# A fused attention kernel's first stage: VectorE operands moved to PSUM, x transposed two chunks ahead, first head's q and k loaded inside the stage

## The chip, the cores and the metric

The kernel runs on one core of a Trainium2 chip. A core has TensorE (PE in the profile), VectorE (DVE), ScalarE (ACT), GpSimd (POOL) and SyncE (SP), which here does nothing but issue DMA transfers. The engines run their own instruction queues in order and wait for each other by semaphores. The metric is device time in microseconds of one execution, lower is better.

## The reference, cut to what matters

```python
mod = (silu(c) @ wmod).reshape(1, 6, 1, -1)             # sa, ca, ga, sb, cb, gb
h = layernorm(x) * (1 + ca) + sa                        # x: 1 x 4096 x 256
q, k, v = split(h @ w_qkv + b_qkv, 3)                   # 16 heads of 16
q = elu(q) + 1;  k = elu(k) + 1
rot_q = apply_rope(q);  rot_k = apply_rope(k)           # pairs turned by cos and sin of the position
attn = (rot_q @ rot_k.T) / (q @ k.T)
x = x + ga * ((attn @ v) @ w_out + b_out)
h = layernorm(x) * (1 + cb) + sb
x = x + gb * two_layers_of_window_attention_and_mlp(h)
```

The change lies in the lines up to `rot_k`, and in the first loads for `attn`.

## The kernel before

`build` runs stages one after another, each a block whose five queues start together and end together. `project_qkv` is the first stage, `ratio_attention` the second, and `close_attention`, `window_attention` and `gated_mlp` follow.

`project_qkv` handles the 4096 rows of x in 8 chunks of 512. Each engine has a `turn(i)` that writes its order out by hand; semaphores tie the turns together. For a chunk, PE transposes x into `ps_x` (`turn_x`) and ACT copies it to `xT` (`keep_x`). POOL adds the two halves (`sum_x`), PE makes the mean from them, DVE subtracts it (`centre`), ACT squares, POOL adds (`sum_squares`), PE makes the variance, ACT takes logarithm and exponential (`rstd`), and DVE multiplies (`norm`, into `hT`). PE then projects q and k in four tiles of 128 rows into `ps_q[:, 0:2]`, and v into `ps_x`. For each tile ACT writes `grown` (Exp) and `pos` (Relu), DVE joins them (`combine`, into `fg`), PE swaps pairs of rows into `ps_q[:, 2:4]`, and DVE makes the rotated tile: `times_cos` into `t1`, `times_sin` into `fg`, `add_rotated`. Both the plain and the rotated tiles are then split into three bf16 parts whose sum is the f32 value: ACT writes `p1`, a subtraction leaves the rest (`rest_plain` on POOL, `rest_rot` on DVE), ACT writes `p2`, POOL writes `p3` (`part3`). SP stores the parts to `qk_parts` in HBM.

`ratio_attention` goes through 16 heads with 8 bodies each (128 bodies of 512 queries). In a body PE makes denominators (`den`, from `kf` and `qf`), ACT and POOL turn them into squared reciprocal square roots `y`, PE makes numerators (from `kr` and `qr`), DVE multiplies, PE multiplies by v (`values`). `kf` and `kr` hold a head's keys in four pieces, loaded by SP from `qk_parts`; one semaphore counts both. In the kernel before, these loads begin when the second stage begins.

Of the kernel before, what the change touches and what calls it, by code (L numbers as in the profile page):

```python
# [10 lines left out]
ds = bass.ds  # L11
# [84 lines left out]
def project_qkv(nc, a, c, s, later, xT, v_all, parts):  # L96


    with ExitStack() as t:
# [3 lines left out]
        QK = 2 * DH  # L103
        PLAIN, ROT = 0, 1
# [43 lines left out]
        def _(sp):  # L148
# [33 lines left out]
            sp.dma_start(c.bout[:], a["L0_attn_b_out"].rearrange("(m p) -> p m", p=P), allow_slow_non_contiguous=True).then_inc(s["bout_loaded"], 16)  # L182
# [9 lines left out]
            sp.wait_ge(s["bout_loaded"], 16)  # L192
# [5 lines left out]
        def _(pool):  # L198
# [14 lines left out]
            def rest_plain(i, g):  # L213
                if there(i):
# [3 lines left out]
                    f = fg[:, i % 2, PLAIN, 2 * g:2 * g + 2]  # L218
                    nc.gpsimd.tensor_tensor(f, f, p1[:, PLAIN, 2 * g:2 * g + 2], ALU.subtract).then_inc(s["rest_plain"], 1)

            def part3(i, kind, g):
                if there(i):
# [4 lines left out]
                    nc.gpsimd.tensor_tensor(p3[:, kind, 2 * g:2 * g + 2], fg[:, i % 2, kind, 2 * g:2 * g + 2], p2[:, kind, 2 * g:2 * g + 2],  # L227
                                            ALU.subtract).then_inc(s[f"part3_{NAME[kind]}"], 1)

            def turn(i):  # L230
                part3(i - 1, PLAIN, 1)
                sum_x(i + 1)
                part3(i - 1, ROT, 0)
                part3(i - 1, ROT, 1)
                sum_squares(i + 1)
                rest_plain(i, 0)
                rest_plain(i, 1)
                part3(i, PLAIN, 0)

            for i in range(-1, NC + 1):  # L240
                turn(i)
# [5 lines left out]
        def _(pe):  # L247
            def turn_x(i):
                if there(i):
                    pe.wait_ge(s[f"x_loaded{i % 2}"], 16 * (i // 2 + 1))  # L250
                    if i >= 2:
                        pe.wait_ge(s["v_kept"], i - 1)
                    for m in range(DH):
                        for tb in range(TB):
                            mm = nc.tensor.transpose(ps_x[:, m, tb * P:(tb + 1) * P], xn[:, i % 2, tb, m * P:(m + 1) * P], c.ident[:])
# [9 lines left out]
            def variance(i):  # L265
                if there(i):
                    pe.wait_ge(s["sqsum_ready"], i + 1)
                    if i:
                        pe.wait_ge(s["ln_done"], i)
                    if i == 2:  # L270
                        pe.wait_ge(s["mod_rest_kept"], 1)
# [10 lines left out]
            def project(i, m):  # L282
                if there(i):
                    pe.wait_ge(s["h_ready"], i + 1)
                    if i or m >= 2:
                        pe.wait_ge(s["pos_ready"], QK * i + m - 1)
                    for k in range(DH):
                        mm = nc.tensor.matmul(ps_q[:, m % 2, :], w[:, k, m * P:(m + 1) * P], hT[:, i % 2, k, :],
# [3 lines left out]
            def swap_pairs(i, m):  # L292
                if there(i):
                    pe.wait_ge(s["plain_ready"], QK * i + m + 1)
                    if i or m >= 2:
                        pe.wait_ge(s["sin_done"], QK * i + m - 1)
                    nc.tensor.matmul(ps_q[:, 2 + m % 2, :], swap[:], fg[:, i % 2, PLAIN, m, :], start=True, stop=True).then_inc(s["rot_psum"], 1)

            def project_v(i):
                if there(i):  # L300
# [10 lines left out]
            def turn(i):  # L311
                project(i, 0)
                project(i, 1)
                if i == 1:
                    pe.wait_ge(s["wmod_rest_loaded"], 16)
                    pe.wait_ge(s["ln_done"], 2)
                    modulate(range(2, 6), ps_s[:, 1, :]).then_inc(s["mod_rest_done"], 1)
                turn_x(i + 1)
                swap_pairs(i, 0)
                project(i, 2)  # L320
                mean(i + 1)
                swap_pairs(i, 1)
                project(i, 3)
                swap_pairs(i, 2)
                variance(i + 1)
                swap_pairs(i, 3)
                project_v(i)
# [6 lines left out]
            pe.wait_ge(s["silu_done"], 1)  # L334
# [3 lines left out]
            pe.wait_ge(s["mod_kept"], 2)  # L338
            pe.wait_ge(s["shift_ready"], 1)
# [6 lines left out]
            mm.then_inc(s["bias_done"], 1)  # L346
            pe.wait_ge(s["w_scaled0"], 1)
            pe.wait_ge(s["w_scaled1"], 1)
            pe.wait_ge(s["bias_kept"], 2)
            for i in range(0, NC + 1):  # L350
# [3 lines left out]
        def _(act):  # L354
# [17 lines left out]
            def deviation(i):  # L372
                if there(i):
                    act.wait_ge(s["ln_done"], i + 1)
                    if i:
                        act.wait_ge(s["h_ready"], i)
                    nc.scalar.activation(rstd[:], lnv[:], ACT.Exp, scale=-0.5).then_inc(s["rstd_ready"], 1)

            def grow(i, m):
                if there(i):  # L380
# [3 lines left out]
                    nc.scalar.activation(grown[:, m % 2, :], ps_q[:, m % 2, :], ACT.Exp, bias=c.bqkv[:, m:m + 1]).then_inc(s["grown_ready"], 1)  # L384

            def positive(i, m):
                if there(i):
                    nc.scalar.activation(pos[:, m % 2, :], ps_q[:, m % 2, :], ACT.Relu, bias=c.bqkv[:, m:m + 1]).then_inc(s["pos_ready"], 1)

            def part1(i, kind, g):  # L390
                if there(i):
# [6 lines left out]
                    nc.scalar.activation(p1[:, kind, 2 * g:2 * g + 2], fg[:, i % 2, kind, 2 * g:2 * g + 2], ACT.Copy)\  # L398
                      .then_inc(s[f"part1_{NAME[kind]}"], 1)

            def part2(i, kind, g):
                if there(i):
# [3 lines left out]
                    nc.scalar.activation(p2[:, kind, 2 * g:2 * g + 2], fg[:, i % 2, kind, 2 * g:2 * g + 2], ACT.Copy)\  # L406
                      .then_inc(s[f"part2_{NAME[kind]}"], 1)

            def turn(i):
                part1(i - 1, ROT, 1)  # L410
                grow(i, 0)
                positive(i, 0)
                grow(i, 1)
                keep_x(i + 1)
                positive(i, 1)
                part2(i - 1, ROT, 1)
                grow(i, 2)
                positive(i, 2)
                part1(i, PLAIN, 0)
                square(i + 1)  # L420
                grow(i, 3)
                positive(i, 3)
                part1(i, ROT, 0)
                logarithm(i + 1)
                part1(i, PLAIN, 1)
                deviation(i + 1)
                part2(i, PLAIN, 0)
                part2(i, ROT, 0)
                part2(i, PLAIN, 1)

# [10 lines left out]
            act.wait_ge(s["bias_kept"], 2)  # L441
            for i in range(0, NC + 1):
# [3 lines left out]
        def _(dve):  # L446
# [9 lines left out]
            def norm(i):  # L456
                if there(i):
                    dve.wait_ge(s["rstd_ready"], i + 1)
                    dve.wait_ge(s["cen_ready"], i + 1)
                    if i >= 2:  # L460
                        dve.wait_ge(s["v_psum"], i - 1)
                    nc.vector.tensor_tensor(hT[:, i % 2], cen[:], bcast(rstd[:], 1, DH), ALU.mult).then_inc(s["h_ready"], 1)

            def combine(i, m):
                if there(i):
                    dve.wait_ge(s["grown_ready"], QK * i + m + 1)
                    dve.wait_ge(s["pos_ready"], QK * i + m + 1)
# [1341 lines left out]
```

## Time and profile before

| what | value |
|---|---|
| median of 3 runs | 4794.53 us (4793.36 to 4798.05) |
| the profiled execution | 4794.25 us |
| its span, first to last instruction | 4792.4 us |
| mean granted TensorE clock in it | 0.979 of full speed |

The profiled execution lies 0.28 us under the median. Times in the rows below are in us from the start of the span, durations marked as mean in ns. "Busy" is the time in which an engine worked on an instruction, waits inside the instruction included. "Idle before" is what an engine waited ahead of an instruction, with what ended the wait behind the arrow.

### The profile page before, as it was taken

The numbers are of one execution on the slowest core, as the hardware profiler recorded it, in microseconds if no ns is written. First come the engines' busy times: TensorE is split into PE (matmuls) and PEld (weight loads), VectorE is DVE, ScalarE is ACT, GpSimd is POOL, SyncE is SP. The second block draws the span as 40 slices with busy tenths as digits, with TensorE's granted clock in tenths as the row PEclk, the third lists the DMA queues.
The fourth block names the chain that finished last, engine by engine and source line by source line (L and its number), as shares of the span: only waits on it lengthen the run. The fifth ranks groups of instructions, "written<-read, shape, count | busy, mean of one in ns | idle before, by whom it ended". The sixth has DMA issues, their size and how long they took to land. (4 is left out here: it accounts for less than half of the span.)

```text
span 4792.4 us, 146584 instructions
## 1 busy us (share of the span) xinstructions
PE 4517.2 (94%) x49556; PEld 2228.4 (46%) x49556; DVE 3861.5 (81%) x5638; ACT 3424.6 (71%) x4607; POOL 3141.6 (66%) x2078
## 2 busy tenths in 40 slices
PE   7689999999999999999999998599998989999899
PEld 4334444444444444444444443267775436777543
DVE  6889999999999999999999997566664236666433
ACT  5589999999999999999999996255553225555422
POOL 5789999999999999999999996122221112222110
PEclk9899999999999999999999999899999999999999
DMA  4401001001100110100001001300000000000000
GB/s 143 161 28 30 22 21 30 28 16 30 28 22 24 29 28 16 29 28 19 26 28 30 16 27 58 136 4 4 4 4 18 0 24 4 4 4 4 0 13 22
DMA packets 136781, 139.09 MB, mean 29 GB/s; under 512 B 43352, under 2 KB 103936, under 8 KB 136704
## 3 DMA queue, kind: packets, MB, share of 16 engines
q1 hardware_dynamic: 136704, 138.27, 9.6%
q8 instruction: 23, 0.38, 0.0%
q14 instruction: 54, 0.44, 0.0%
HBM read 92.05 MB, written 46.14 MB: 29 GB/s over the span
## 5 line engine op out<-in xcount | busy, mean ns | idle before, releaser
L711 POOL TENSOR_TENSOR y<-y 128x1024 f32<-128x1024 f32 x1408 | 2620.1, 1894 | 76.6 <-ACT y L804 76.0
L840 DVE TENSOR_TENSOR wt<-ps_n,y 128x512 f32<-128x512 f32 x4096 | 2607.7, 685 | 53.3 <-PE ps_n L729 30.0
L804 ACT ACTIVATE y<-ps_d 128x1024 f32<-128x1024 f32 x2048 | 1990.7, 1031 | 192.8 <-PE ps_d L729 113.6
L729 PE MATMUL ps_n<-qr,kr 96*32 96x512 bf16 x16384 | 1435.1, 380 | 0.0
L729 PE MATMUL ps_d<-qf,kf 96*32 96x512 bf16 x16416 | 1253.4, 379 | 7.7 <-DMA kr<-qk_parts 6.0
L747 PE MATMUL ps_o<-wt,v_pair 128*32 128x512 f32 x8200 | 1068.8, 594 | 6.5 <-DVE wt L840 0.5
L729 PEld LDWEIGHTS ps_n<-qr,kr 96*32 96x32 bf16 x16384 | 443.5, 95 | 795.3 <-DVE wt L840 531.3
L729 PEld LDWEIGHTS ps_d<-qf,kf 96*32 96x32 bf16 x16416 | 445.3, 96 | 595.7 <-issue 229.6
L812 ACT ACTIVATE y<-y 128x1024 f32<-128x1024 f32 x640 | 681.4, 1065 | 0.0
L1326 ACT ACTIVATE wa_pr<-wa_sm,wa_mn 128x256 f32<-128x256 f32 x512 | 254.2, 497 | 323.6 <-DVE wa_mn L1409 323.6
L1153 POOL TENSOR_TENSOR wa_u<-wa_u,wa_vs 128x256 f32<-128x256 f32 x64 | 46.6, 729 | 659.5 <-DVE wa_vs L1377 659.5
L1196 PE MATMUL wa_ps_p<-w_qkv_l,wa_hst 128*128 128x512 f32 x768 | 370.7, 620 | 15.0 <-POOL wa_hst L1139 15.0
L747 PEld LDWEIGHTS ps_o<-wt,v_pair 128*32 128x32 f32 x8200 | 246.8, 111 | 198.4 <-DVE osb L828 63.3
L1698 DVE SCALAR_TENSOR_TENSOR mlp_hm<-mlp_ps_a,b,mlp_ge 128x512 f32<-128x512 f32 x96 | 71.9, 749 | 323.2 <-PE mlp_ps_a L1581 315.2
L1659 ACT ACTIVATE mlp_ge<-mlp_ps_g,b 128x512 f32<-128x512 f32 x96 | 65.9, 687 | 338.5 <-PE mlp_ps_g L1581 338.5
L1534 POOL TENSOR_TENSOR mlp_sqsum<-mlp_sq 128x512 f32<-128x512 f32 x16 | 20.3, 1268 | 373.3 <-ACT mlp_sq L1636 373.3
L1237 PEld LDWEIGHTS wa_ps_ov<-wa_vv,wa_pT 128*128 128x128 f32 x2048 | 243.3, 192 | 30.8 <-issue 30.8
L1237 PE MATMUL wa_ps_ov<-wa_vv,wa_pT 128*128 (+1 forms) x2048 | 242.8, 272 | 1.1 <-issue 1.1
L1196 PEld LDWEIGHTS wa_ps_p<-w_qkv_l,wa_hst 128*128 128x128 f32 x768 | 137.9, 193 | 186.0 <-issue 186.0
L1581 PE MATMUL mlp_ps_g<-mlp_hn,w 128*128 128x512 f32 (+1 forms) x384 | 186.2, 608 | 7.5 <-DVE mlp_hn L1689 7.5
L1333 ACT ACTIVATE wa_pT<-wa_ps_t 128x1024 f32<-128x1024 f32 x128 | 131.1, 1025 | 86.7 <-PE wa_ps_t L1223 86.7
L1404 DVE TENSOR_TENSOR wa_sm<-wa_ps_sc,wa_masks 128x1024 f32<-128x1024 f32 x128 | 156.0, 1219 | 43.7 <-PE wa_ps_sc L1214 43.6
(155 smaller groups left out, 4064.2 us busy)
## 6 DMA issues: line engine op xcount, KB each, us to landing
qk_parts<-p SPq DMA_DIRECT2D x48, 512.0 KB, 3.4
value_groups<-osb SPq DMA_DIRECT2D x512, 32.0 KB, 1.6
og<-value_groups SPq DMA_DIRECT2D x32, 512.0 KB, 7.2
qf<-qk_parts SPq DMA_DIRECT2D x128, 48.0 KB
qr<-qk_parts SPq DMA_DIRECT2D x128, 48.0 KB
kf<-qk_parts SPq DMA_DIRECT2D x64, 96.0 KB
kr<-qk_parts SPq DMA_DIRECT2D x64, 96.0 KB
xn<-in_L_attn_x SPq DMA_DIRECT2D x8, 512.0 KB, 4.8
```

Of the source, the lines that this page charges most:

```text
L711: nc.gpsimd.tensor_tensor(y[:, r], y[:, r], y[:, r], ALU.mult).then_inc(sq_pool, 1)
L729: mm = nc.tensor.matmul(out[COLS * g:COLS * (g + 1)], stationary[:, at + COLS * g:at + COLS * (g + 1)], moving, start=True, stop=True)
L747: nc.tensor.matmul(ps_o[32 * g:32 * g + 32, :], v_pair[:, tile, :], wt[:, tile % WRING, :], start=(quad == 0), stop=(quad == QUADS - 1)).t ...
L804: nc.scalar.activation(y[:, u % YRING], ps_d[:, u % 2], ACT.Abs_reciprocal_sqrt).then_inc(rsqrt_done, 1)
L812: nc.scalar.activation(y[:, q % YRING], y[:, q % YRING], ACT.Square).then_inc(sq_act, 1)
L840: nc.vector.tensor_tensor(wt[:, tile % WRING, :], ps_n[:, tile % NRING, :], y[:, u % YRING, tile % 2, :], ALU.mult).then_inc(w_ready, 1)
L1196: mm = nc.tensor.matmul(ps_p[:, n, :], hst[:, par, k, :], w[:, k, n * INNER:(n + 1) * INNER], start=(k == 0), stop=(k == DH - 1))
L1237: mm = nc.tensor.matmul(ps_o[:, h // 2, (h % 2) * FD:(h % 2 + 1) * FD], pT[:, g, r * 2 + xx, slot, :], vv[:, ds(at[slot] + h * FD, FD)], s ...
L1326: nc.scalar.activation(pr[:, g, hh, :], sm[:, g, hh, :], ACT.Exp, bias=mn[:, g, hh:hh + 1], scale=-1.0, accum_out=den[:, par, h:h + 1]).th ...
L1333: nc.scalar.activation(pT[:, g].rearrange("p h s n -> p (h s n)"), ps_t[:].rearrange("p a n -> p (a n)"), ACT.Copy)\
L1404: nc.vector.tensor_tensor(sm[:, g].rearrange("p (r x) n -> p r x n", r=2), ps_s[:].rearrange("p r (x n) -> p r x n", x=2), bcast(bcast(mas ...
L1581: return nc.tensor.matmul((ps_g if n else ps_a)[at:at + size, x % 2, :], w1[:, k, n * HID + lo:n * HID + lo + size], hn[:, par, k, :], sta ...
```

## The change

In `project_qkv` the operands and the order change:

- DVE instructions that read two SBUF tensors now read one from SBUF and one from PSUM, except `times_cos`. `combine` takes `ps_q` and `grown`; ACT makes `grown` with a Relu from PSUM and then an Exp in place, and `pos` is gone. `times_sin` and `add_rotated` work in place in `ps_q[:, 2:4]`, where the rotated tile stays until `rest_rot` has subtracted its first part; only the rest goes to SBUF (`rest`). `rstd` is written to `ps_s[:, 1]` in PSUM, and `norm` reads it there.
- A swap of pairs for the second half of the tiles therefore waits for `rest_rot` of the first half. `hT` has one buffer instead of two.
- x is loaded three chunks ahead and transposed two ahead; `project(i + 1, 0)` and `(i + 1, 1)` stand at the end of turn i.
- SP loads the first three pieces of the first head's keys and both of its q buffers after chunks 2, 4 and 6, having waited for the stores that they read.

In `ratio_attention` `kf` and `kr` have a semaphore each, so a numerator waits for its own piece; at a head's end the loads of `kf` and `kr` are issued in a staggered order; the dummy `values` stands behind two `den` instead of ahead of them; the memset of `wt` covers half of it.

```diff
+class HeadBuffers:
+    def load(self, sp, dst, f, of_k, row, col, n, done):
+        rows = self.parts[:, 2 * (2 * f + of_k):2 * (2 * f + of_k) + 2].rearrange("t m p n -> t (m p) n")
+        at = 0
+        for i, group in enumerate((3, 2, 1)):
...
+            sp.dma_start(dst[at:at + group * E], src).then_inc(done, 16)
+            at += group * E
...
             for i in range(NC):
-                load_x(i + 2)
+                load_x(i + 3)
...
                 store(i, 2, ROT)
+                if i >= 2 and i % 2 == 0:
+                    for n in range(NPART):
+                        for name in NAME:
+                            sp.wait_ge(s[f"stored{n + 1}_{name}"], 16 * i)
+                    head_buffers.load_kf(sp, 0, i // 2 - 1)
+                    head_buffers.load_kr(sp, 0, i // 2 - 1)
+                    if i <= 4:
+                        head_buffers.load_q(sp, 0, (i // 2 - 1) * CH, i // 2 - 1)
...
             def swap_pairs(i, m):
-                        pe.wait_ge(s["sin_done"], QK * i + m - 1)
+                        pe.wait_ge(s["rest_rot"], 2 * i + m // 2)
...
             def deviation(i):
-                    nc.scalar.activation(rstd[:], lnv[:], ACT.Exp, scale=-0.5).then_inc(s["rstd_ready"], 1)
+                    nc.scalar.activation(ps_s[:, 1, :], lnv[:], ACT.Exp, scale=-0.5).then_inc(s["rstd_ready"], 1)
...
             def norm(i):
-                    nc.vector.tensor_tensor(hT[:, i % 2], cen[:], bcast(rstd[:], 1, DH), ALU.mult).then_inc(s["h_ready"], 1)
+                    nc.vector.tensor_tensor(hT[:], cen[:], bcast(ps_s[:, 1, :], 1, DH), ALU.mult).then_inc(s["h_ready"], 1)
...
             def combine(i, m):
-                    nc.vector.scalar_tensor_tensor(out=fg[:, i % 2, PLAIN, m, :], in0=grown[:, m % 2, :], scalar=1.0, in1=pos[:, m % 2, :],
-                                                   op0=ALU.min, op1=ALU.add).then_inc(s["plain_ready"], 1)
+                    nc.vector.scalar_tensor_tensor(out=fg[:, i % 2, m, :], in0=ps_q[:, m % 2, :], scalar=b_plus[:, m:m + 1],
+                                                   in1=grown[:, m % 2, :], op0=ALU.add, op1=ALU.max).then_inc(s["plain_ready"], 1)
...
-                    nc.vector.tensor_tensor(f, f, t1[:], ALU.add).then_inc(s["rot_ready"], 1)
+                    nc.vector.tensor_tensor(ps_q[:, 2:4], ps_q[:, 2:4], t1[:], ALU.add).then_inc(s["rot_ready"], 1)
...
-                    nc.vector.tensor_tensor(f, f, p1[:, ROT, 2 * g:2 * g + 2], ALU.subtract).then_inc(s["rest_rot"], 1)
+                    nc.vector.tensor_tensor(rest[:, 2 * g:2 * g + 2], ps_q[:, 2:4], p1[:, ROT, 2 * g:2 * g + 2], ALU.subtract).then_inc(s["rest_rot"], 1)
...
-            def numerator(nt, slot, tile):
+            def numerator(nt, k_ready, slot, tile):
+                if tile % (2 * KUNITS) == 0:
+                    pe.wait_ge(kr_loaded[tile // (2 * KUNITS)], k_ready)
```

On DVE, in the middle of the first stage, the row from one `norm` to the next of the kernel before begins as follows (`hT` is the result of `norm`, `fg` the f32 tiles, `t` and `p` stand for `t1` and `p1`):

```order
L462 TENSOR_TENSOR hT<-cen,rstd 128x1024
L486 TENSOR_TENSOR fg<-ps_q,sin 128x512
L494 TENSOR_TENSOR fg<-fg,t 128x1024
L507 TENSOR_TENSOR v_all<-ps_x,bv 128x1024
L470 SCALAR_TENSOR_TENSOR fg<-grown,pos 128x512
L500 TENSOR_TENSOR fg<-fg,p 128x1024
L486 TENSOR_TENSOR fg<-ps_q,sin 128x512
L470 SCALAR_TENSOR_TENSOR fg<-grown,pos 128x512
L477 TENSOR_TENSOR t<-fg,cos 128x1024
L453 TENSOR_TENSOR cen<-xT,ps_s 128x1024
```

At the same place the changed kernel has these:

```order
L528 TENSOR_TENSOR hT<-cen,ps_s 128x1024
L542 TENSOR_TENSOR t<-fg,cos 128x1024
L549 TENSOR_TENSOR ps_q<-ps_q,sin 128x512 x2
L556 TENSOR_TENSOR ps_q<-ps_q,t 128x1024
L535 SCALAR_TENSOR_TENSOR fg<-ps_q,b_plus,grown 128x512
L563 TENSOR_TENSOR rest<-ps_q,p 128x1024
L535 SCALAR_TENSOR_TENSOR fg<-ps_q,b_plus,grown 128x512
L519 TENSOR_TENSOR cen<-xT,ps_s 128x1024
L542 TENSOR_TENSOR t<-fg,cos 128x1024
```

Behind `norm` there now stand `times_cos`, two `times_sin` and `add_rotated` of the chunk in hand ahead of the first `combine` of the next, and each row but `t<-fg,cos` has a `ps_` tile among its inputs.

On PE, the second stage began with the dummy product into `ps_o`, and its first row waits for q and for both memsets:

```order
L784 MATMUL ps_o<-wt,v_pair 32x512 [waits q_loaded0,cleared]
L784 MATMUL ps_o<-wt,v_pair 32x512 x3
L729 MATMUL ps_d<-qf,kf 32x512 [waits k_loaded0]
L729 MATMUL ps_d<-qf,kf 32x512 x15
L729 MATMUL ps_d<-qf,kf 32x512 [waits rsqrt_done]
```

It now begins with the first sixteen products of `den`:

```order
L781 MATMUL ps_d<-qf,kf 32x512 [waits kf_loaded0,q_loaded0]
L781 MATMUL ps_d<-qf,kf 32x512 x15
L839 MATMUL ps_o<-wt,v_pair 32x512 [waits cleared]
L839 MATMUL ps_o<-wt,v_pair 32x512 x3
L781 MATMUL ps_d<-qf,kf 32x512 [waits rsqrt_done]
```

The dummy product moved behind two `den`, and only it waits for the memsets.

## Rows read from the trace of the kernel before

**Rows 1.** The page's first line.
```profile
span 4792.4 us, 146584 instructions
```

**Rows 2.** Stage one, norms 2 to 7: window, length, busy time (instructions) per engine, clock, DMA.
```profile
76.70:200.10 123.40, 96.48 (x258) 47.80 (x258) 116.47 (x86) 79.90 (x101) 100.73 (x41) 0.91 0.51 167
```

**Rows 3.** DVE by line, stage one (0 to 240 us): busy us, mean ns, idle before.
```profile
L470 DVE SCALAR_TENSOR_TENSOR fg<-grown,pos 128x512 f32<-128x512 f32 x32 | 35.2, 1100 | 14.1 <-ACT grown L384 7.2 <-ACT pos L388 6.9
L494 DVE TENSOR_TENSOR fg<-fg,t 128x1024 f32<-128x1024 f32 x16 | 34.5, 2158 | 0.3
L477 DVE TENSOR_TENSOR t<-fg,cos 128x1024 f32<-128x1024 f32 x16 | 34.1, 2130 | 0.6
L462 DVE TENSOR_TENSOR hT<-cen,rstd 128x1024 f32<-128x1024 f32 x8 | 23.0, 2877 | 0.2 <-ACT rstd L377 0.2
L486 DVE TENSOR_TENSOR fg<-ps_q,sin 128x512 f32<-128x512 f32 x32 | 21.9, 683 | 5.6 <-PE ps_q L297 5.1
L500 DVE TENSOR_TENSOR fg<-fg,p 128x1024 f32<-128x1024 f32 x16 | 21.4, 1335 | 0.0
L507 DVE TENSOR_TENSOR v_all<-ps_x,bv 128x1024 f32<-128x1024 f32 x8 | 9.7, 1212 | 0.9 <-PE ps_x L307 0.9
```

**Rows 4.** Timeline of DVE and of POOL around 110 us: start, duration, instruction.
```profile
109.68 0.69 DVE L470 SCALAR_TENSOR_TENSOR fg<-grown,pos 128x512 f32<-128x512 f32 x1 [1.20 <-ACT grown L384]
113.23 3.04 DVE L477 TENSOR_TENSOR t<-fg,cos 128x1024 f32<-128x1024 f32 x1
...
112.61 5.65 POOL L227 TENSOR_TENSOR p<-fg,p 128x1024 bf16<-128x1024 f32 x2
```

**Rows 5.** POOL's subtraction `rest_plain` in stage one: ns min/median/max.
```profile
L219 POOL TENSOR_TENSOR fg<-fg,p x16: 2122/2948/3109, 41.7 to 223.2; 128x1024 f32<-128x1024 f32 x16
```

**Rows 6.** Timeline of PE, chunks 0 and 1: two weight loads in sequence, v, transposes.
```profile
51.02 0.19 PEld L288 LDWEIGHTS ps_q<-hT,w_qkv 128*128 128x128 f32 x1 [0.24 <-issue]
51.45 0.19 PEld L288 LDWEIGHTS ps_q<-hT,w_qkv 128*128 128x128 f32 x1 [0.24 <-issue]
...
43.63 3.62 PE L307 MATMUL ps_x<-w_qkv,hT 128*128 128x256 f32 x16
...
56.66 1.07 PE L255 MATMUL ps_x<-ident,xn 128*128 128x128 f32 x8
```

**Rows 7.** Timeline of all engines at the second stage's start.
```profile
240.04 3.51 POOL L704 MEMSET wt<- 128x4096 f32 x1 [3.93 <-POOLq L99]
243.49 0.95 POOL L705 MEMSET v_pair<- 128x1024 f32 x1
244.16 1.88 SPq L640 DMA_DIRECT2D kf<-qk_parts  x3
246.11 1.94 PE L784 MATMUL ps_o<-wt,v_pair 128*32 128x512 f32 x8 [18.34 <-DMA qr<-qk_parts]
252.38 1.90 PE L729 MATMUL ps_d<-qf,kf 96*32 96x512 bf16 x16 [4.33 <-DMA kr<-qk_parts]
254.63 1.96 PE L729 MATMUL ps_d<-qf,kf 96*32 96x512 bf16 x16 [0.36 <-ACT y L804]
257.25 0.69 DVE L840 TENSOR_TENSOR wt<-ps_n,y 128x512 f32<-128x512 f32 x1 [25.19 <-PE ps_n L729]
258.41 1.05 PE L729 MATMUL ps_d<-qf,kf 96*32 96x512 bf16 x8 [1.39 <-DMA kr<-qk_parts]
```

**Rows 8.** Waits, 400 to 2900 us (second stage): total us, times, longest us.
```profile
PEld ps_d L729 <- DMA kr<-qk_parts: 3.2, 7, 1.0
```

**Rows 9.** DMA issues, 75 to 210 us: count, size, median us to landing.
```profile
qk_parts<-p SPq DMA_DIRECT2D x33, 512.0 KB, 3.9
```

**Rows 10.** Timeline of PE, two neighbouring groups of tiles in the second stage.
```profile
758.55 0.61 PE L729 MATMUL ps_d<-qf,kf 96*32 96x512 bf16 x8
758.99 0.39 PE L729 MATMUL ps_n<-qr,kr 96*32 96x512 bf16 x4
...
761.14 0.61 PE L729 MATMUL ps_d<-qf,kf 96*32 96x512 bf16 x8
761.57 0.39 PE L729 MATMUL ps_n<-qr,kr 96*32 96x512 bf16 x4
```

More of the change, by code:

```diff
@@ L252, in turn_x @@
                         pe.wait_ge(s["v_kept"], i - 1)
+                    if i:
+                        pe.wait_ge(s["xT_kept"], i)
                     for m in range(DH):
@@ L349, in _ @@
             pe.wait_ge(s["bias_kept"], 2)
-            for i in range(0, NC + 1):
+            project(0, 0)
+            project(0, 1)
+            for i in range(NC):
                 turn(i)
@@ L383, in grow, with take @@
                         act.wait_ge(s["plain_ready"], QK * i + m - 1)
-                    nc.scalar.activation(grown[:, m % 2, :], ps_q[:, m % 2, :], ACT.Exp, bias=c.bqkv[:, m:m + 1]).then_inc(s["grown_ready"], 1)
-            def positive(i, m):
+                    nc.scalar.activation(grown[:, m % 2, :], ps_q[:, m % 2, :], ACT.Relu, bias=minus_b[:, m:m + 1], scale=-1.0)\
+                      .then_inc(s["low_ready"], 1)
+            def grow(i, m):
                 if there(i):
-                    nc.scalar.activation(pos[:, m % 2, :], ps_q[:, m % 2, :], ACT.Relu, bias=c.bqkv[:, m:m + 1]).then_inc(s["pos_ready"], 1)
+                    act.wait_ge(s["low_ready"], QK * i + m + 1)
+                    nc.scalar.activation(grown[:, m % 2, :], grown[:, m % 2, :], ACT.Exp, scale=-1.0).then_inc(s["grown_ready"], 1)
+            def take(i, kind, g):
+                if kind == PLAIN:
+                    return fg[:, i % 2, 2 * g:2 * g + 2]
+                return rest[:, 2 * g:2 * g + 2]
             def part1(i, kind, g):
@@ L440, in _ @@
             nc.scalar.activation(w[:, 1, :], w[:, 1, :], ACT.Copy, scale=c.mod[:, 1, 1:2]).then_inc(s["w_scaled1"], 1)
-            act.wait_ge(s["bias_kept"], 2)
-            for i in range(0, NC + 1):
+            keep_x(1)
+            act.wait_ge(s["bias_kept"], 3)
+            low(0, 0)
+            grow(0, 0)
+            low(0, 1)
+            grow(0, 1)
+            low(0, 2)
+            grow(0, 2)
+            square(1)
+            for i in range(NC):
                 turn(i)
@@ L545, in turn @@
                 add_rotated(i, 0)
-                times_sin(i, 2)
-                combine(i, 3)
-                times_cos(i, 1)
-                rest_rot(i, 0)
-                norm(i + 1)
-                times_sin(i, 3)
+                combine(i, 3)
+                keep_v(i)
+                rest_rot(i, 0)
+                if i == 1:
+                    keep_rest()
+                norm(i + 1)
+                times_cos(i, 1)
+                times_sin(i, 2)
             dve.wait_ge(s["silu_exp"], 1)
@@ L778, in body @@
                     values((quad - 1) % QUADS)
-            pe.wait_ge(cleared, 2)
             pe.wait_ge(q_loaded[0], LOADS)
-            for g in range(GROUPS):
-                nc.tensor.matmul(ps_o[32 * g:32 * g + 32, :], v_pair[:, 0, :], wt[:, 0, :], start=True, stop=False)
             for u in range(AHEAD):
+                if u == 2:
+                    pe.wait_ge(cleared, 2)
+                    for g in range(GROUPS):
+                        nc.tensor.matmul(ps_o[32 * g:32 * g + 32, :], v_pair[:, 0, :], wt[:, WRING - 1, :], start=True, stop=False)
                 if u >= 2:
                     pe.wait_ge(rsqrt_done, u - 1 + RS0)
-                den(0, u, LOADS)
+                den(0, u, K_LOADS)
             with pe.Fori(0, BODIES // 2) as i:
```

263 lines of the change are left out of this document (136 added, 127 removed).

## The prediction

> **What bounds the kernel now.** The change touches only the first 300 us of a span of 4792.4 us [rows 1] and the loads at each head's end, so I read the busy time of the stages first. Between the second and the eighth `norm` stage one repeats every 123.40 / 5 = 24.68 us, and DVE is busy 116.47 of the 123.40 us: 23.3 per chunk, against 20.1 on POOL, 19.3 on PE and 16.0 on ACT [rows 2]. DVE sets the pace.
>
> Then the DVE groups by line, to see whether it works or waits in that time [rows 3]. Two shapes occur. With 512 columns, `times_sin`, which reads PSUM and SBUF, takes 683 ns, and `combine`, which reads two SBUF tensors, takes 1100. With 1024 columns, `keep_v` (PSUM and SBUF) takes 1212 ns; `add_rotated`, `times_cos` and `norm`, each of two SBUF tensors, take 2158, 2130 and 2877. The timeline shows that this is waiting: one `combine` takes 0.69 us, and a `times_cos` that started 0.62 us into two POOL instructions took 3.04 [rows 4]. POOL pays as well: `rest_plain` takes 2.12 us at best and 2.95 in the median [rows 5]. So a two-SBUF-tensor DVE instruction and a POOL one don't run side by side, while a DVE instruction with a PSUM operand keeps its length.
>
> The Trainium skill says the same as a rule (page "SBUF — State Buffer", section "Who interferes with whom"): a VectorE instruction with two SBUF inputs contends with a GpSimd instruction that reads SBUF, one with at most one SBUF input doesn't. By this rule the sum below stands; without it the third rival holds.
>
> **Stage one, removed.** The groups that lose their second SBUF tensor give back what lies above the clean length, 0.683 us for 512 columns and 1.212 for 1024 [rows 3]:
> - `combine`, 32 of them: 35.2 - 32 x 0.683 = 13.3 us
> - `add_rotated`, 16: 34.5 - 16 x 1.212 = 15.1
> - `norm`, 8: 23.0 - 8 x 1.212 = 13.3
> - `rest_rot`, 16: 21.4 - 16 x 1.212 = 2.0
>
> The sum is 43.7 us. `times_cos` keeps two SBUF tensors and its excess, 34.1 - 16 x 1.212 = 14.7.
>
> Whether an in-place operation in PSUM costs more no row shows, since no DVE instruction of before writes there. The nearest rows (`times_sin` reads PSUM at 683 ns, `combine` SBUF alone at 0.69 us [rows 3, 4]) give a difference of zero, which I take. As the upper end I take 0.2 us for each of the six that write PSUM in a chunk, 8 x 6 x 0.2 = 10 us; a gain from it is not excluded, but is hidden in the rows' 0.01.
>
> A rule that speaks against the change: the page "VectorE: DVE Perf Modes" of the Trainium skill (section "The TRN2 errata — SBUF-src ops pay a fixed extra latency per instruction") gives a PSUM source 120 fixed cycles and an SBUF source 58. By an estimate from that page the 9 instructions per chunk that move would pay 62 cycles at 0.96 GHz, 65 ns each, 4.6 us in all. The trace shows no such difference between the two lines just named, so the sum goes without it.
>
> **Stage one, moved.** The first `combine` of a chunk waited 7.2 us in all for ACT's `grown` [rows 3], because the projection that feeds it starts behind `norm` and DVE had only 3 instructions to cover it. Now `times_cos`, two `times_sin` and `add_rotated` stand there: 1.2 + 2 x 0.68 + 1.2 = 3.8 us, against four passes of PE at 0.43 (weight loads follow each other at 51.02 and 51.45 [rows 6]), a Relu and an Exp of 0.68 each: 3.1 us. That covers it. Of the 7.2 I count 5, since new waits come in (below): x two chunks ahead makes ACT's copy and POOL's sum early rather than late. Bounds 0 and 7.2.
>
> **Is another engine next?** Per chunk, at clean lengths: DVE 23.3 - 43.7 / 8 = 17.8 us. ACT has as many instructions as before, 16.0. POOL's eight take at most 8 x 2.12 = 17.0 [rows 5]. PE has 28 passes of 512 columns at 0.43, v at 3.62, transposes at 1.07 [rows 6]: 16.7 at full clock. All four lie between 16.0 and 17.8, so none takes the whole gain back, but any late link shows at once. With 1.4 us of idle time per chunk as before (24.68 - 23.3), less the part just covered, the period comes to 18 to 18.5 us.
>
> What waits newly: `swap_pairs` of tile 2 waits for `rest_rot` of the first half, behind it stand the last swaps, both projections of the next chunk and so ACT's next Relu. Its loop is swap 0.9, two `times_sin` 1.4, `add_rotated` 1.2, ACT's `p1` 1.1, `rest_rot` 1.2: 5.8 us, twice per chunk 11.6, under 18. On SP 6 or 12 head loads are put in after chunks 2, 4 and 6. Three take 1.88 us to issue [rows 7], so 3.8 to 7.5 us; behind them are the x of four chunks on (not needed for another chunk) and the stores of `p1`, whose buffer ACT needs again one chunk later. A store lands 3.9 us after its issue [rows 9]; 7.5 + 0.5 + 3.9 = 12 of 18 us, hidden unless stores land much later. Two tiny DVE instructions and PE's early transposes lie in the start-up.
>
> Stage one: 43.7 + 5 = 48.7 us less.
>
> **The second stage's start.** Now the first `den` waits until 252.38, the first DVE product starts at 257.25, 17.2 us after the stage's start at 240.04, and the second piece of keys costs another 1.39 at 258.41 [rows 7]. After: sixteen `den` products 1.90 run beside the memsets (half of 3.51, plus 0.95: 2.7); then the dummy product 1.94, sixteen more 1.96, and 0.66 from their end to the first DVE product: 7.3 us. Gain 17.2 - 7.3 + 1.4 = 11.3 us. Bounds: 9.9 if the second wait was covered anyway, 13 if the dummy product runs at twice the clock and the fill shortens too. The fourth piece is still loaded here (3.8 us of issue), and needed four groups of tiles into the first body.
>
> **Heads.** Waits of `den` for keys sum to 3.2 us over the rest of the stage [rows 8]. `kf` is now released by the last `den`, before the last numerator, and is loaded earlier. Gain 3, bounds 0 and 3.2. The extra wait per `kr` piece stands in PE's queue 4 x 128 times. Every second group of tiles already has such a wait for keys in its first `den`; of two neighbours these take 758.99 - 758.55 = 0.44 and 761.57 - 761.14 = 0.43 us [rows 10]. So it costs 0.01 us at most, some 5 us over all 512, and I take none.
>
> **Sum.** 48.7 + 11.3 + 3 = 63 us from the profiled 4794.25 us: **4731 us**. The median lies 0.28 above that execution, which is nothing here.
>
> **The rivals.**
> 1. A late link sets the period: stores that land at 7 us instead of 3.9, or PE at a granted clock of 0.8, where its 16.7 us become 20.9. The clock was 0.91 on average in this stretch [rows 2]. At 20.5 us a chunk, 7 periods x 2.2 = 15 us are lost: 4746. For it: all engines are close. Against: PE's idle time shrinks.
> 2. Everything hides: the period falls to 16.7, PE's. Then 7 x 1.6 = 11 us more are gained: 4720. For it: `times_cos` meets fewer POOL instructions when these are shorter.
> 3. The change doesn't do what it says: an instruction with one SBUF operand still waits for POOL. Then the 43.7 stay, only 5 + 11.3 + 3 are gained: 4775. Against it: `keep_v` at 1212 ns, though POOL is busy 100.7 of 123.4 us [rows 2, 3].
> 4. Slower: the wait on `kr` interrupts PE's stream in every quarter of a body. From 63 / 512 = 0.12 us each it eats the whole gain; at 0.2 us it costs 102 us: 4833. Against it: rows 10, which show 0.01.
>
> **How the numbers follow.** Chances: forecast 0.56 (its own range 4722 to 4740), rival 1 0.19, rival 2 0.13, rival 3 0.05, rival 4 0.04, and 0.03 for an outcome near zero from a partial rival 4. A measurement of this kernel can tell about 0.2%, 10 us, from no change. Faster: 0.56 + 0.19 + 0.13 + 0.05 = 0.93; same 0.03; slower 0.04. The range takes in rivals 1 and 2 with the bounds of PSUM writes and of the second stage's start: 4714 to 4757; outside remain rivals 3 and 4 and their tails.
>
> **What would show it.** Right: `norm` and `add_rotated` at about 1.2 us, `combine` at 0.7, `rest_plain` at a median near 2.1; norms 18 to 18.5 us apart; the second stage starting near 191 us and its first DVE product 7 to 8 us later; no waits for `kr` or `kf` after it; bodies as long as before. Wrong: PSUM-writing instructions above 0.9 or 1.4 us, PE or ACT waiting for `rest_rot` or for stores in every chunk, or longer gaps ahead of numerators in each body.

## The result, and the profile after

The changed kernel takes 4725.9 us in the median of 4 runs (4724.5 to 4731.38), the kernel before, on the same chip, 4796.29 (4 runs, 4793.36 to 4800.69). The ratio is 0.9855, with a 95% interval of 0.9838 to 0.9872. The profiled execution lost 67.9 us of span. Marks in the two traces divide that:

| from, to | before, us | after, us | difference | forecast |
|---|---|---|---|---|
| start to the second stage's start (POOL's first memset there) | 240.04 | 189.51 | -50.5 | -48.7 |
| from there to the first copy-out (`osb`) of the second stage | 24.26 | 12.87 | -11.4 | -11.3 |
| first to last copy-out, 128 bodies | 2695.76 | 2690.69 | -5.1 | -3 |
| the rest | 1832.33 | 1831.48 | -0.9 | 0 |

The page's first line, and the busy times in two windows of stage one: from the third `norm` to the eighth (five periods), and from there to the second stage. Columns as in [rows 2].

```profile
span 4724.5 us, 146715 instructions
68.50:155.90 87.40, 83.08 (x254) 44.39 (x252) 82.66 (x86) 78.56 (x101) 80.62 (x40) 1.00 0.71 232
155.90:189.50 33.60, 17.10 (x44) 8.26 (x44) 20.03 (x22) 18.55 (x22) 25.20 (x12) 0.77 0.67 227
```

The period is 87.40 / 5 = 17.48 us, 24.68 in [rows 2]. PE, POOL, DVE and ACT are busy 83, 81, 83 and 79 of 87 us, the waits of POOL and DVE for each other included: nothing has much room left. (These are the same five periods of the same norms that the prediction reads from [rows 2]; by count they run from the third to the eighth, not from the second.) PE's busy time per chunk fell from 19.3 to 16.6 us, at a granted clock of 1.00 (its upper level, 2.4 GHz, throughout), where it was 0.91 on average. The second row is the stage's end, where the last chunk runs out: none is busy for more than 25.2 of 33.6 us.

DVE by line, then POOL's splitting instructions by line, both up to 190 us; columns as in [rows 3]. Behind them one POOL line's ns min/median/max, which answers to [rows 5].

```profile
L542 DVE TENSOR_TENSOR t<-fg,cos 128x1024 f32<-128x1024 f32 x16 | 23.9, 1493 | 0.0
L535 DVE SCALAR_TENSOR_TENSOR fg<-ps_q,b_plus,grown 128x512 f32<-128x512 f32 x32 | 23.9, 746 | 9.8 <-ACT grown L441 9.7
L549 DVE TENSOR_TENSOR ps_q<-ps_q,sin 128x512 f32<-128x512 f32 x32 | 21.3, 692 | 4.2 <-PE ps_q L348 4.2
L556 DVE TENSOR_TENSOR ps_q<-ps_q,t 128x1024 f32<-128x1024 f32 x16 | 19.6, 1227 | 0.3
L563 DVE TENSOR_TENSOR rest<-ps_q,p 128x1024 f32<-128x1024 f32 x16 | 19.5, 1220 | 2.3 <-ACT p L456 2.2
L570 DVE TENSOR_TENSOR v_all<-ps_x,bv 128x1024 f32<-128x1024 f32 x8 | 9.8, 1223 | 2.2 <-PE ps_x L358 2.2
L528 DVE TENSOR_TENSOR hT<-cen,ps_s 128x1024 f32<-128x1024 f32 x8 | 9.7, 1214 | 3.6 <-ACT ps_s L428 3.6
```

```profile
L276 POOL TENSOR_TENSOR p<-fg,p 128x1024 bf16<-128x1024 f32 x16 | 40.1, 2521 | 0.6 <-ACT p L464 0.6
L267 POOL TENSOR_TENSOR fg<-fg,p 128x1024 f32<-128x1024 f32 x16 | 34.2, 2136 | 1.3 <-ACT p L456 1.3
L276 POOL TENSOR_TENSOR p<-rest,p 128x1024 bf16<-128x1024 f32 x16 | 34.1, 2131 | 5.1 <-DMA qk_parts<-p 5.1
...
L267 POOL TENSOR_TENSOR fg<-fg,p x16: 2119/2134/2149, 39.9 to 176.8; 128x1024 f32<-128x1024 f32 x16
```

Each DVE group that gave up its second SBUF tensor now runs at its clean length, except `combine`, which takes 746 ns where 683 were expected, and `rest_plain` on POOL takes 2.13 us, where [rows 5] had a median of 2.95. All 32 `combine` take between 735 and 752 ns, so this is the new form's own length and no waiting for POOL.

The timeline at the second stage's start answers to [rows 7]:

```profile
189.51 1.80 POOL L756 MEMSET wt<- 128x2048 f32 x1 [4.33 <-POOLq L136]
189.70 1.90 PE L781 MATMUL ps_d<-qf,kf 96*32 96x512 bf16 x16 [13.35 <-PEq L136]
192.26 1.94 PE L839 MATMUL ps_o<-wt,v_pair 128*32 128x512 f32 x8 [0.66 <-POOL v_pair L757]
193.96 1.93 PE L781 MATMUL ps_d<-qf,kf 96*32 96x512 bf16 x16
196.54 0.69 DVE L894 TENSOR_TENSOR wt<-ps_n,y 128x512 f32<-128x512 f32 x1 [15.87 <-PE ps_n L781]
```

The first `den` starts 0.2 us into the stage, and the first DVE product at 7.0 us instead of 17.2. PE's granted clock was 0.50 (its lower level, 1.2 GHz) from 15 us ahead of the stage, 13.35 of which PE stood idle, until 12.2 us into it, and 1.00 from there on. Waits of PE for keys, 3.2 us in [rows 8], no longer occur. The stores of the parts land 3.6 us after their issue, 3.9 in [rows 9].

### The profile page after: what moved, and what is told of

The parts are those of the page before. It is cut to its first block and busy times, and to the rows that moved or that the text cites. A ratio compares the mean times of both kernels' runs of the same rounds, so it can differ in the third digit from the quotient of the medians.

```text
span 4724.5 us, 146715 instructions
## 1 busy us (share of the span) xinstructions
PE 4495.7 (95%) x49556; PEld 2199.5 (47%) x49556; DVE 3808.3 (81%) x5640; ACT 3420.4 (72%) x4607; POOL 3109.0 (66%) x2078
## 5 line engine op out<-in xcount | busy, mean ns | idle before, releaser
L781 PEld LDWEIGHTS ps_n<-qr,kr 96*32 96x32 bf16 x16384 | 433.2, 95 | 817.5 <-DVE wt L894 591.8
```

The source lines that it names most:

```text
L781: mm = nc.tensor.matmul(out[COLS * g:COLS * (g + 1)], stationary[:, at + COLS * g:at + COLS * (g + 1)], moving, start=True, stop=True)
```

## The experiments

The measured values first. "Start" is that of the second stage, "period" that between the third and the eighth `norm`, "bodies" the time from first to last copy-out, all from the profiled execution. Four kernels below (`e4`, `e7`, `e9`, `e10`) have the changed kernel's first stage instruction for instruction, and start the second between 186.04 and 188.00 us where the changed kernel has 189.51: starts tell apart only what differs by more than these 3.5 us, and the 50.5 us won by then could as well have been 54.0.

| run | median us | ratio to before (95%) | start | period | bodies |
|---|---|---|---|---|---|
| before | 4796.29 | 1 | 240.04 | 24.68 | 2695.76 |
| changed | 4725.9 | 0.9855 (0.9838 to 0.9872) | 189.51 | 17.48 | 2690.69 |
| e1_late_loads | 4733.17 | 0.9866 (0.9849 to 0.9882) | 185.36 | 17.48 | 2691.95 |
| e2_norm_sbuf | 4732.36 | 0.9855 (0.9838 to 0.9871) | 192.56 | 18.03 | 2690.27 |
| e3_all_sbuf | 4783.92 | 0.9973 (0.9961 to 0.9986) | 247.90 | 25.87 | 2690.13 |
| e4_keys_together | 4723.68 | 0.9846 (0.983 to 0.9863) | 187.71 | 17.66 | 2690.24 |
| e5_before_norm_psum | 4788.66 | 0.9982 (0.9973 to 0.9992) | 235.25 | 23.85 | 2695.39 |
| e6_rot_sbuf | 4751.46 | 0.9905 (0.9887 to 0.9922) | 210.50 | 20.75 | 2690.63 |
| e7_joint_wait | 4737.9 | 0.9876 (0.9859 to 0.9894) | 186.04 | 17.46 | 2701.50 |
| e8_comb_sbuf | 4738.57 | 0.9877 (0.986 to 0.9895) | 203.24 | 19.18 | 2690.40 |
| e9_wait_each_tile | 4727.06 | 0.985 (0.9834 to 0.9867) | 186.99 | 17.50 | 2689.98 |
| e10_one_count | 4732.01 | 0.9865 (0.9849 to 0.9882) | 188.00 | 17.63 | 2692.97 |
| e11_combine_first | 4751.96 | 0.9905 (0.9888 to 0.9921) | 211.78 | 21.09 | 2690.05 |

### Operands or order

**All operands back, order kept.**

```diff
-nc.vector.tensor_tensor(hT[:], cen[:], bcast(ps_s[:, 1, :], 1, DH), ALU.mult)
+nc.vector.tensor_tensor(hT[:], cen[:], bcast(rstd[:], 1, DH), ALU.mult)
...
-nc.vector.scalar_tensor_tensor(out=fg[:, i % 2, m, :], in0=ps_q[:, m % 2, :], scalar=b_plus[:, m:m + 1],
-                               in1=grown[:, m % 2, :], op0=ALU.add, op1=ALU.max)
+nc.vector.scalar_tensor_tensor(out=fg[:, i % 2, m, :], in0=grown[:, m % 2, :], scalar=1.0,
+                               in1=pos[:, m % 2, :], op0=ALU.min, op1=ALU.add)
...
-nc.vector.tensor_tensor(ps_q[:, 2:4], ps_q[:, 2:4], t1[:], ALU.add)
+f = rest[:, 2 * g:2 * g + 2]
+nc.vector.tensor_tensor(f, f, t1[:], ALU.add)
```

> The changed kernel's order of instructions and its early loads, but the operands of before: norm and combine read two SBUF tensors, and the rotated half is kept in SBUF. Theory (the operands gave the gain in the first stage): norm near 2.9 us, add_rotated near 2.1, combine near 1.1, the period back to 22 to 24.5 us, 4760 to 4775 us. Rival (the order gave it, x two chunks ahead above all): the period stays at 17.5 to 19 us, the time at 4726 to 4738.

The swaps of PE still wait for `rest_rot` in this kernel. The whole gain of stage one is gone, and 7.9 us more: the stage ends later than in the kernel before, and the 4783.92 us lie above the expected range. DVE by line, up to 240 us:

```profile
L539 DVE SCALAR_TENSOR_TENSOR fg<-grown,pos 128x512 f32<-128x512 f32 x32 | 48.1, 1502 | 8.9 <-ACT grown L444 8.7
L563 DVE TENSOR_TENSOR rest<-rest,t 128x1024 f32<-128x1024 f32 x16 | 41.5, 2594 | 0.3
L571 DVE TENSOR_TENSOR rest<-rest,p 128x1024 f32<-128x1024 f32 x16 | 32.5, 2029 | 1.1 <-ACT p L459 1.1
L531 DVE TENSOR_TENSOR hT<-cen,rstd 128x1024 f32<-128x1024 f32 x8 | 9.7, 1215 | 3.6 <-ACT rstd L432 3.6
```

Three groups are longer than ever, but `norm`, expected at 2.9 us, takes 1.215. The timeline of DVE and then POOL says why:

```profile
127.42 1.21 DVE L531 TENSOR_TENSOR hT<-cen,rstd 128x1024 f32<-128x1024 f32 x1
...
131.40 2.68 DVE L563 TENSOR_TENSOR rest<-rest,t 128x1024 f32<-128x1024 f32 x1
134.00 2.61 DVE L539 SCALAR_TENSOR_TENSOR fg<-grown,pos 128x512 f32<-128x512 f32 x1
136.53 3.14 DVE L571 TENSOR_TENSOR rest<-rest,p 128x1024 f32<-128x1024 f32 x1
...
129.55 1.36 POOL L254 TENSOR_TENSOR hsum_p<-xT 128x512 f32<-128x512 f32 x1 [6.00 <-ACT xT L413]
130.87 2.13 POOL L278 TENSOR_TENSOR p<-rest,p 128x1024 bf16<-128x1024 f32 x1
132.96 3.11 POOL L269 TENSOR_TENSOR fg<-fg,p 128x1024 f32<-128x1024 f32 x1
136.02 2.57 POOL L278 TENSOR_TENSOR p<-fg,p 128x1024 bf16<-128x1024 f32 x1
```

POOL is idle for 6 us ahead of 129.55, and `norm` at 127.42 meets nothing. From 130.87 on the ends (start plus duration) show the two engines taking turns, an instruction each: POOL ends at 133.00, DVE 1.08 later at 134.08, POOL 1.99 later at 136.07, DVE 0.54 later at 136.61 (512 columns), POOL 1.98 later at 138.59, DVE 1.08 later at 139.67. Each instruction starts while the other still has its turn, and its length is the rest of that turn and its own. So the excess belongs to the encounter, not to the instruction. The Trainium skill (page "SBUF — State Buffer", section "Who interferes with whom") says that DVE's second pair of SBUF ports is GpSimd's as well and an exclusive lock; this timeline agrees, turn by turn.

**One operand at a time.** The same three edits, one by one.

> Only the reciprocal standard deviation goes back to SBUF, so that norm reads two SBUF tensors. Theory (two SBUF tensors wait for POOL, one does not): the 8 norms go from 1.21 us to as much as 2.9, and since PE waits for norm before its next projections and is busy 95% of the steady period, most of that shows: 6 to 13 us more, 4732 to 4739. Rival (it was the new order that made norm short, because POOL is at another place then): norm stays at 1.2 to 1.5 us and the time within 3 us of the changed kernel.

> The changed kernel with the rotated half alone back in SBUF: times_sin writes there, and add_rotated and rest_rot read two SBUF tensors; norm and combine stay on PSUM. Theory (two SBUF tensors beside POOL): add_rotated near 2.2 us or above, rest_rot 1.3 to 2.0, the period 19.5 to 22 us, 4742 to 4765. Rival (norm and combine carried the gain; the rotated half is cheap to move): the period below 18.5, within 5 us of the changed kernel.

> The changed kernel with combine alone in the form of before: ACT writes both Relu and Exp to SBUF and combine reads these two. Theory: combine 0.9 to 1.5 us instead of 0.75, the period 18.5 to 21 us, 4732 to 4755. Rival (combine stands where POOL waits, so that it meets little): combine at 0.7 us, within 3 us of the changed kernel.

One DVE row of each, in the same order:

```profile
L531 DVE TENSOR_TENSOR hT<-cen,rstd 128x1024 f32<-128x1024 f32 x8 | 14.5, 1809 | 3.7 <-ACT rstd L431 3.6
```

```profile
L559 DVE TENSOR_TENSOR rest<-rest,t 128x1024 f32<-128x1024 f32 x16 | 40.6, 2536 | 0.3
```

```profile
L536 DVE SCALAR_TENSOR_TENSOR fg<-grown,pos 128x512 f32<-128x512 f32 x32 | 41.5, 1298 | 8.0 <-ACT grown L441 8.0
```

All three medians lie inside their ranges. For `norm` alone the start, 3.1 us later, lies within the 3.5 us; its row and the period show it, the total does not.

If the turns add up, their sum per chunk is a bound like that of an engine. It can be estimated from the turns above: POOL has six instructions of 1024 columns at 1.99 us and two sums of 512 (1.27 alone, as `sum_squares` in the changed kernel, less the same 0.13 by which 1.99 is shorter than 2.12), 14.2 us; each DVE instruction of two SBUF tensors adds 1.08, or 0.54 with 512 columns.

| kernel | DVE instructions of two SBUF tensors, per chunk | turns, us | period, us |
|---|---|---|---|
| changed | 2 `times_cos` | 16.4 | 17.48 |
| e2 | and `norm` | 17.5 | 18.03 |
| e8 | 2 `times_cos`, 4 `combine` | 18.5 | 19.18 |
| e6 | 2 `times_cos`, 2 `add_rotated`, 2 `rest_rot` | 20.7 | 20.75 |
| e5 | as e6, and 4 `combine` | 22.9 | 23.85 |
| before, e3 | as e5, and `norm` | 23.9 | 24.68, 25.87 |

Each period lies 0 to 2 us above its sum, an estimate. That speaks for this sum as what set the pace before, and not DVE's own work: DVE's 23.3 us per chunk were its work and the turns of POOL that it waited for. The sum is a lower bound and no more: in the changed kernel PE's 16.6 us stand beside its 16.4, and `e11` below has the same turns and a period of 21.09.

**The order broken at one place.**

```diff
-                times_sin(i - 1, 3)
-                add_rotated(i - 1, 1)
                 combine(i, 0)
+                times_sin(i - 1, 3)
+                add_rotated(i - 1, 1)
                 rest_rot(i - 1, 1)
```

> The changed kernel with the first combine of a chunk moved ahead of the last times_sin and of add_rotated of the chunk before, so that only times_cos and one times_sin stand between norm and it. Theory (the new order covers the way from norm over PE and ACT to combine): the idle time ahead of combine grows from 9.7 to 20 us or more, the period from 17.5 to 18.5 or more, 4734 to 4742. Rival (PE sets the period and DVE has slack for it): the period stays below 17.8, the time within 3 us of the changed kernel.

Right in direction and too small: `combine`'s idle time is 20.9 us, the period 21.09, and 22 us of the first stage's gain are lost, though its turns are those of the changed kernel. DVE by line up to 240 us:

```profile
L535 DVE SCALAR_TENSOR_TENSOR fg<-ps_q,b_plus,grown 128x512 f32<-128x512 f32 x32 | 23.8, 745 | 20.9 <-ACT grown L441 20.8
L563 DVE TENSOR_TENSOR rest<-ps_q,p 128x1024 f32<-128x1024 f32 x16 | 19.5, 1218 | 8.7 <-ACT p L456 8.7
```

DVE waits, and what it does late is `add_rotated`, so that ACT's `p1`, `rest_rot` and with it the next swap come late as well (8.7 us instead of 2.3).

**One operand in the old order.** In the kernel before, `rstd` goes to PSUM. With it PE's next variance, which writes the same PSUM tile, waits for `norm` instead of the logarithm, as it does in the changed kernel.

> The kernel before with one edit alone: the reciprocal standard deviation is written to PSUM, so that norm reads one SBUF tensor. Theory of the sum (each instruction's excess is its own): norm falls from 2.88 to 1.21 us, the other groups keep their means, and the second stage starts up to 13.3 us earlier: 4781 to 4788 us. Rival (the contention lies between POOL's total work and whatever DVE instructions of two SBUF tensors are left, so that what one is spared another gets): norm falls to 1.21 all the same, combine, add_rotated and times_cos grow, and the stage starts less than 4 us earlier: 4791 to 4797.

Between the two: the start is 4.8 us earlier. DVE by line up to 240 us, against [rows 3]:

```profile
L470 DVE SCALAR_TENSOR_TENSOR fg<-grown,pos 128x512 f32<-128x512 f32 x32 | 38.0, 1188 | 17.4 <-ACT pos L388 13.7 <-POOL p L227 1.8 <-ACT grown L384 1.2
L494 DVE TENSOR_TENSOR fg<-fg,t 128x1024 f32<-128x1024 f32 x16 | 28.5, 1781 | 0.3
L507 DVE TENSOR_TENSOR v_all<-ps_x,bv 128x1024 f32<-128x1024 f32 x8 | 9.8, 1221 | 5.7 <-PE ps_x L307 5.7
L462 DVE TENSOR_TENSOR hT<-cen,ps_s 128x1024 f32<-128x1024 f32 x8 | 9.7, 1215 | 0.2 <-ACT ps_s L377 0.2
```

`norm` gave back its 13.3 us. `combine` grew by 2.8 and `add_rotated` fell by 6.0, so the rival's account by groups is wrong too; the idle time ahead of `combine`, `v` and `times_sin` grew by 3.3 + 4.8 + 2.8 = 10.9 us. So what `norm` is spared is in part spent waiting for ACT and PE. The turns that were taken out are 8 x 1.08 = 8.6 us, 1.08 per period; the period fell by 0.83.

### The early loads

```diff
-                    head_buffers.load_kf(sp, 0, i // 2 - 1)
-                    head_buffers.load_kr(sp, 0, i // 2 - 1)
...
+            buffers.load_q(sp, 0, 0, 0)
+            for p in range(PIECES):
+                buffers.load_kf(sp, 0, p)
+                buffers.load_kr(sp, 0, p)
+            buffers.load_q(sp, 0, CH, 1)
```

> All loads of the first head stand at the start of the second stage again, none inside the first; the rest is as changed. If the early loads are worth what the prediction says (11.3 us), the second stage still starts near 189.5 us, the first DVE product comes about 17 us after it instead of 7.0, and the time is 4735 to 4739 us, 10 to 13 above the changed kernel. If the 30 load issues cost the first stage something on SP (a rival), the first stage ends earlier than 189.5, by up to 5 us, and the loss is 6 us or less. If the second stage hides the loads anyway, the time stays at 4726.

Timeline at the second stage's start:

```profile
185.36 1.80 POOL L751 MEMSET wt<- 128x2048 f32 x1 [3.70 <-POOLq L136]
...
194.69 1.90 PE L776 MATMUL ps_d<-qf,kf 96*32 96x512 bf16 x16 [22.53 <-DMA kf<-qk_parts]
...
200.36 0.69 DVE L889 TENSOR_TENSOR wt<-ps_n,y 128x512 f32<-128x512 f32 x1 [23.89 <-PE ps_n L776]
```

The outcome lies between the expectations. The first DVE product comes 15.0 us after the stage's start, and 7.0 in the changed kernel: the early loads are worth 8 us up to there. By the first copy-out (19.0 against 12.9) 6 are left, and the clock accounts for the rest. PE's granted clock rose to 1.00 (2.4 GHz) 14.4 us into the stage in `e1`, ahead of its first product, and 12.2 us into it in the changed kernel, where the stretch from first product to first copy-out ran at 0.56 on average and took 5.84 us; in `e1` it ran at 1.00 and took 4.01. The moment varies: `e9` and `e4`, with the changed kernel's first stage and early loads, see the rise after 6.3 and 7.6 us and reach the first copy-out at 10.60 and 10.75, `e10` and `e7` after 11.6 and 12.4 us, and reach it at 12.77 and 13.11. Against the first two, `e1` loses 8.3 to 8.4 us.

At the copy-out `e1` is still 5.2 us ahead of the kernel before (24.26 less 19.0). Of these, 2.2 lie ahead of the first product, with the edits that `e1` keeps (`den` waits for `kf` alone, the memset is halved, the dummy product comes later), none of which was tried alone. The other 3.0 lie behind it, where the kernel before ran at 0.59 on average and waited longer for its second piece of keys (1.39 us [rows 7], 0.63 in `e1`).

The loads cost the first stage about 1 us: from the eighth `norm` (152.6) to the stage's start it takes 32.8 us without them, and 33.5 to 34.1 with them in the changed kernel, `e4`, `e7`, `e9` and `e10`. The total does not settle it: the medians differ by 7 us, the ratios by 0.0011, which is 5 us, and their intervals overlap.

### The keys of the next heads

**Released together.** `next_kf` and `next_kr` both wait for `num_done`, piece by piece, as before; `den` and the numerators keep their separate counts.

```diff
-                sp.wait_ge(den_done, h * (NC * UNITS) + ((NC - 1) * UNITS + (p + 1) * KUNITS))
+                sp.wait_ge(num_done, h * (NC * TILES) + ((NC - 1) * TILES + (p + 1) * (TILES // PIECES)))
```

> The next head's kf and kr are both released by the last numerators again, one piece after the other, instead of kf by the last denominators. Theory: the 5.1 us between the first and the last copy-out of the bodies that the change won come back, with waits of PE for keys at the heads' starts: 4729 to 4732 us. Rival (the separate counts on kr won it, and the release point does nothing): 4724 to 4728, and the waits for keys stay away.

The rival: 2690.24 us, no waits. The earlier release of `kf` is worth nothing.

**Waited for together.** `den` waits for both semaphores, then, in the next kernel, for one count over both.

```diff
                     pe.wait_ge(kf_loaded[u // KUNITS], k_ready)
+                    pe.wait_ge(kr_loaded[u // KUNITS], k_ready)
...
-                if tile % (2 * KUNITS) == 0:
-                    pe.wait_ge(kr_loaded[tile // (2 * KUNITS)], k_ready)
```

> The changed kernel with the keys as before in full: kf and kr of the next head released together by the last numerators, and every fourth denominator group waits for both (the last run undid only the release, and the time between first and last copy-out stayed at 2690.2 us). Theory (the joint wait of the denominators for kf and kr costs the 5 us): 2694 to 2696 us between these copy-outs, with waits of PE for kr at the starts of heads, 4728 to 4731. Rival (the 5 us come from the first stage's change of buffers or from the number of waits): 2690 to 2691 us, no waits, 4724 to 4727.

> The changed kernel with the keys as in the kernel before, this time with one count for kf and kr, so that every fourth denominator group has one wait for both (the last run had two waits there and showed bodies of 21.17 us in turn with 21.04). Theory (to wait for kr already in the denominators costs the 5 us): 2694 to 2696 us between first and last copy-out, all of the loss in the first body of each head, bodies of 21.03 else; 4728 to 4732. Rival (only the second wait instruction cost time): 2690 to 2691 us, 4723 to 4727.

The first overshot, 2701.50 us, but little of it is waiting for keys (1.2 us): bodies of 21.17 us stand in turn with bodies of 21.04, in all heads. With one count this is gone, and 2692.97 remain, 2.3 to 3.0 above the kernels with separate counts (2689.98 to 2690.69 in eight of them; the ninth, `e1`, has a first body longer by 1.6). Of the loss 1.3 us lie in the heads' first bodies, 21.13 on average instead of 21.05; the rest is 0.01 us in the others. So to wait for `kr` in the denominators costs 2.3 of the 5.1 us, somewhat less than half. The other 2.8 lie at the heads' ends too: their last and first bodies together are 2.9 us longer in the kernel before than in `e10`, where PE waits 0.2 us for keys instead of 3.5. What shortened these waits stays open: `e10` does not restore the order in which the kernel before issued the six transfers of a piece, and no run tried that alone.

**Waits at every numerator.** `if tile % (2 * KUNITS) == 0:` becomes `if True:`.

> The changed kernel, but every numerator tile waits for its piece of kr, 32 waits per body instead of 4, so 3584 more in all. Theory (a wait that is already met costs PE 0.01 us at most): the body stays between 21.03 and 21.3 us, the time 4726 to 4762. Rival (such a wait breaks PE's stream, 0.12 us each): the body grows by 28 x 0.12 = 3.4 us, 5150 us.

The body is 21.027 us in the median, not above 21.033 of the changed kernel: 3584 more waits cost nothing, and the rival is out.

## Why the prediction was right, and where it was not

The total lies 5 us below the forecast. The mechanism, DVE instructions that wait for POOL because both their tensors lie in SBUF, was right; several terms were not, and that they add up to nearly the right sum is in part luck. By its steps:

- **DVE sets the pace.** Its 23.3 us per chunk were read as DVE's own limit. They hold the turns of POOL that it waited for; the sum of both engines' turns, 23.9 us by the estimate above, lies nearer to the period of 24.68.
- **The 43.7 us of lifted waiting.** The four groups went from 114.1 us [rows 3] to 72.7, by 41.4. The 2 us that are missing are `combine`, 0.746 instead of 0.683, in a form whose length no row of the kernel before showed. That the operands do it is shown by `e3`, and every DVE row above excludes rival 3.
- **`times_cos` keeps its 14.7 us.** Wrong, and the largest miss: 4.5 were left (16 x 0.281), 10.2 us more gained. The step took the excess as the instruction's own; the timeline of `e3` shows that it is the rest of POOL's turn, and so depends on how far into that turn DVE comes. The encounter itself stayed: in both kernels the first `times_cos` of most chunks meets a `part3` of POOL. Before, in six of eight chunks, it started 0.6 us into that instruction and took 3.04 [rows 4]; in the changed kernel, in five of eight, it starts 1.3 to 1.65 us into it and takes 1.57 to 1.89:

```profile
112.32 1.57 DVE L542 TENSOR_TENSOR t<-fg,cos 128x1024 f32<-128x1024 f32 x1
...
110.68 2.12 POOL L276 TENSOR_TENSOR p<-fg,p 128x1024 bf16<-128x1024 f32 x1
```

The mean of `times_cos` goes from 1.33 us (`e1`) to 1.88 (`e11`, where it starts 0.23 us into that POOL instruction). What moved the start by a microsecond, the new order of DVE or that of POOL and ACT, was not taken apart.

- **5 us less idle time by the order.** Wrong as a term: ahead of `combine` it fell by 4.3 us (5.4 of the 9.8 that are left lie in the first chunk, as many as in the kernel before), ahead of `norm`, `rest_rot` and `v` it rose by 3.4, 2.3 and 1.3. The idle time ahead of all eight groups of DVE (with `centre`) is 31.5 us, 30.5 before. But the order is worth far more than 5 us: without the cover ahead of `combine` 22 us are lost (`e11`), and without the operands the order, with its new waits and the early loads, loses 7.9 (`e3`). A sum of separate terms can't say that; it came out because its errors, 10 us too little for `times_cos` and 8 too much for this and for `combine`, nearly offset each other, which is luck.
- **The period of 18 to 18.5 us.** 17.48, between that and rival 2's 16.7. The forecast's PE floor was right (16.6 us busy), and rival 1's lower clock didn't come: 1.00 in the window.
- **In-place operations in PSUM at no cost.** 692 against 683 ns and 1227 against 1212, less than 1 us in the stage. The page "VectorE: DVE Perf Modes" of the Trainium skill (section "The TRN2 errata — SBUF-src ops pay a fixed extra latency per instruction") would have a PSUM source cost more than an SBUF one, 65 ns by the estimate in the prediction. `norm` shows none: 1214 ns with `ps_s`, 1215 with `rstd` and POOL idle. Here the measurement decides.
- **The second stage's start, 11.3 us.** 11.4, and the first product at 7.0 us (forecast 7.3). Up to that product the account holds: 10.2 us gained of a forecast 9.9, 8 of them by the loads. That the whole agrees to 0.1 us is luck: with the clock of `e7` or `e9` the same loads would have gained 11.1 or 13.7, and the first stage pays about 1 for them.
- **Heads, 3 us.** 5.1. The reason given, the earlier release of `kf`, failed (`e4`); 2.3 are the separate wait (`e10`), what brought the other 2.8 is open.
- **No cost of the waits on `kr`.** Right (`e9`).

## What to carry to other kernels

Where DVE and POOL work side by side, count their turns at SBUF as if these were an engine of their own: all of POOL's work and DVE's instructions of two SBUF tensors, at the length that each has in its turn. Where that sum is near the period, as in the kernel before, moving operands to PSUM pays until the next engine's sum is reached, provided that the order covers the way over the other engines (`e11`). At a stage's start and a loop's edge, cost the waits one by one: here it mattered what a consumer waits for (`e10`), and not when a transfer is released (`e4`).

## What the runs showed of the hardware that was not expected

- That turns go by whole instructions was in no term of the sum: a DVE instruction of 512 columns that needs 0.68 us took 2.61, because POOL's turn of 1.99 came first.
- 28 more waits per body ahead of numerators cost nothing (21.027 us), while a second wait ahead of four `den` groups made every other body 0.13 us longer (21.17 and 21.04). Why only every other one was not tried.
- At the second stage's start PE's granted clock rose from 0.50 to 1.00 after 6.3 to 12.4 us in five kernels with the same first stage, and the first copy-out came after 10.6 to 13.1 us accordingly.
- PE's granted clock in the steady part of stage one rose from 0.91 on average [rows 2] to 1.00, the upper level (2.4 GHz), when the period fell; in `e3`, with a period of 25.87, it was 0.91 again, in `e11`, with 21.09, 0.97.
